# Attention loop of four heads instead of one, with the calls within a slot in a new order

**Trace summary.** How to read it: one execution, slowest core, us unless ns; L and a number is a source line. 1 busy time by engine, 2 the same in 40 slices (tenths; PEclk the granted TensorE clock), 3 DMA queues, 4 the chain that set the end, 5 groups by cost and what they waited for, 6 DMA issues and landing times. The chain is left out here.

```text
span 4544.9 us, 140716 instructions
## 1 busy us (share of the span) xinstructions
PE 4097.2 (90%) x55040; PEld 2764.6 (61%) x55040; DVE 3137.5 (69%) x5498; ACT 2203.9 (48%) x3621; POOL 1464.8 (32%) x2668
## 2 busy tenths in 40 slices
PE   4799989999999999999899999999997888999999
PEld 2566666666666666666666666666665445555555
DVE  3788888888888888888888888888884232222222
ACT  2566565666656666656566665666664101111110
POOL 0344444444444444444444444444453000000000
PEclk8899999999999999999999999999999898999999
DMA  1000010000000000000000000000000000000000
GB/s 32 13 18 17 18 19 15 16 16 17 15 16 17 16 16 16 17 16 19 18 16 16 15 17 15 18 15 16 15 17 8 28 19 29 27 14 23 18 14 18
DMA packets 292776, 79.91 MB, mean 18 GB/s; under 512 B 224736, under 2 KB 286496, under 8 KB 292128
## 3 DMA queue, kind: packets, MB, share of 16 engines
q1 hardware_dynamic: 292128, 70.63, 7.3%
HBM read 55.91 MB, written 14.68 MB: 16 GB/s over the span
## 5 line engine op out<-in xcount | busy, mean ns | idle before, releaser
L999 DVE SCALAR_TENSOR_TENSOR y<-PJ,par,y 128x509 f32<-128x509 f32 (+2 forms) x1152 | 859.3, 746 | 57.9 <-ACT y L1252 30.7
L475 POOL TENSOR_TENSOR kq<-kq,tot 128x512 f32<-128x512 f32 x384 | 434.3, 1131 | 808.7 <-PE SC L614 805.3
L918 DVE TENSOR_TENSOR kq<-kq,tot 128x1024 f32<-128x1024 f32 x384 | 545.3, 1420 | 22.4 <-PE SC L614 21.3
L614 PEld LDWEIGHTS SC<-kq 128*32 128x32 f32 x20480 | 384.3, 115 | 167.8 <-issue 93.7
L614 PE MATMUL SC<-kq 128*32 128x128 f32 x20480 | 449.8, 243 | 40.3 <-DVE kq L896 32.8
L1252 ACT ACTIVATE y<-PJ,par 128x512 f32<-128x512 f32 x384 | 261.8, 682 | 315.3 <-PE PJ L571 313.5
L1603 ACT ACTIVATE e_act_g<-PJ 128x512 f32<-128x512 f32 x144 | 86.0, 597 | 648.6 <-PE PJ L1563 648.6
L475 POOL TENSOR_TENSOR kq<-kq,dec 128x512 f32<-128x512 f32 x64 | 96.1, 1502 | 871.1 <-PE SC L614 871.1
L1619 DVE TENSOR_TENSOR e_mid<-e_act_g,SC 128x512 f32<-128x512 f32 x144 | 99.0, 687 | 397.4 <-PE SC L1563 352.1
L498 POOL TENSOR_TENSOR pr<-lb,xs 64x15 f32<-64x15 f32 (+7 forms) x960 | 314.3, 327 | 181.3 <-DMA lb<-a_dram 116.1
L501 POOL TENSOR_TENSOR xs<-xs,pr 64x15 f32<-64x15 f32 (+7 forms) x960 | 285.1, 297 | 75.3
(11 more groups left out here) (204 smaller groups left out, 8172.2 us busy)
## 6 DMA issues: line engine op xcount, KB each, us to landing
xmc<-x_dram SPq DMA_DIRECT2D x128, 64.0 KB, 2.6
e_up<-in_L_ffn_expert_gate_up SPq DMA_DIRECT2D x16, 512.0 KB, 4.6
w_k<-in_L_attn_wk SPq DMA_DIRECT2D x32, 128.0 KB, 2.3
w_q<-in_L_attn_wq SPq DMA_DIRECT2D x32, 128.0 KB, 2.1
w_v<-in_L_attn_wv SPq DMA_DIRECT2D x32, 128.0 KB, 2.5
wo<-in_L_attn_wo SPq DMA_DIRECT2D x32, 128.0 KB, 2.4
a_dram<-c16b SPq DMA_DIRECT2D x64, 64.0 KB, 2.2
lb<-a_dram SPq DMA_DIRECT2D x64, 64.0 KB, 2.1
```

What stands on the lines that cost most here:

```text
L475: pool.tensor_tensor(kv[:, :, 0, :], kv[:, :, 0, :], bc(up, m), ALU.mult).then_inc(kr_step, 1)
L614: mm = pe.matmul(SC[32 * g:32 * g + 32, o:o + 32 * z], kq[r][:, 2, u, lo:lo + 32], kq[r][:, 0:z, u, lo:lo + 32], start=True, stop=True)
L918: dve.tensor_tensor(qv, qv, low.unsqueeze(1).unsqueeze(3).to_broadcast([128, 2, nb, m]), ALU.mult).then_inc(kq_step, 1)
L999: dve.scalar_tensor_tensor(out=y[u][:, s:], in0=PJ[u][:, 0:S - s], scalar=par[:, TAPS * x + j:TAPS * x + j + 1], in1=y[u][:, s:], op0=ALU. ...
```

**Old kernel.**

| | before |
|---|---|
| median of 3 runs | 4547.63 us (4546.56 to 4548.19) |
| profiled execution, its own time | 4546.85 us |
| its span | 4544.9 us, 140716 instructions |
| PE busy | 4097.2 us (90%) |
| PE weight load busy | 2764.6 us (61%) |
| DVE busy | 3137.5 us (69%) |
| ACT busy | 2203.9 us (48%) |
| POOL busy | 1464.8 us (32%) |
| mean granted TensorE clock | 0.958 of full speed |
| instruction queues (q8, q14) | 7.93 MB and 1.34 MB |

**Reference program.**

```python
q = _short_conv(h @ wq, conv_q)            # 4 taps along the sequence, then silu
k = _short_conv(h @ wk, conv_k)
v = _short_conv(h @ wv, conv_v)
g = -exp(A_log)[:, None] * softplus(h @ f_a @ f_b + dt_bias)
beta = sigmoid(h @ b_w)
q = _l2norm(q) * scale; k = _l2norm(k)
def step(St, inp):                         # along the sequence
    qt, kt, vt, gt, bt = inp
    St = St * exp(gt)[..., None]
    err = einsum('bhk,bhkv->bhv', kt, St)
    St = St + bt[..., None, None] * kt[..., None] * (vt - err)[..., None, :]
    return St, einsum('bhk,bhkv->bhv', qt, St)
og = o * sigmoid(h @ g_a @ g_b)
og = og * rsqrt(mean(og * og) + EPS)
x = x + (og * onorm_w) @ wo
```

**Change tried.** The loop body becomes four heads, that is eight slots, and runs 7 times instead of 29; what is left over stands as straight code behind the loop. Two slots are added at the ends in which no pair is live, so they issue nothing. The calls within a slot are the same on each engine, in a new order on SyncE's queue, TensorE, VectorE and ScalarE; GpSimd's order stays. A wait of ScalarE's `forget` is written with the head's number, and its value is the same.

```diff
--- before.py
+++ after.py
@@ -311,14 +311,9 @@
         ogn_ready, op_done, acc_step = sem("ogn_ready"), sem("op_done"), sem("acc_step")
         gate_done, gate_ready = sem("gate_done"), sem("gate_ready")
         SUBS = 2 + 2 * (SUB - 1)
+        HEADS_PER_LOOP = 4
+        LOOPS = (H - 3) // HEADS_PER_LOOP
         NLEV = len(LEVELS)
-
-        def slots(slot):
-            for i in range(-2, 2):
-                slot(0, i)
-            yield
-            for c in range(5):
-                slot(H - 2, c)
 
         def pair(h, c, d):
 
@@ -327,12 +322,15 @@
             return hh, half, p, (not isinstance(p, int)) or 0 <= p < PAIRS
 
         def run(eng, slot):
-            steps = slots(slot)
-            next(steps)
-            with eng.Fori(1, H - 2) as h:
-                for c in range(2):
-                    slot(h, c)
-            next(steps, None)
+            for i in range(-3, 2):
+                slot(0, i)
+            if LOOPS:
+                with eng.Fori(0, LOOPS) as i:
+                    for c in range(2 * HEADS_PER_LOOP):
+                        slot(i * HEADS_PER_LOOP + 1, c)
+            rest = LOOPS * HEADS_PER_LOOP + 1
+            for c in range(2 * (H - rest) + 2):
+                slot(rest, c)
 
         def tot_of(k):
 
@@ -431,13 +429,13 @@
                 blocks_out(h, c)
                 load_wo(h, c)
                 blocks_in(h, c)
+                inverse_out(h, c, 0)
+                inverse_out(h, c, 1)
                 load_w(h, c, 1)
-                inverse_out(h, c, 0)
                 load_w(h, c, 0)
-                inverse_out(h, c, 1)
                 inverse_in(h, c)
+                load_fb(h, c)
                 load_gb(h, c)
-                load_fb(h, c)
                 load_w(h, c, 2)
 
             run(sp, slot)
@@ -781,49 +779,49 @@
 
             def slot(h, c):
                 merge(h, c, 0)
+                merge(h, c, 1)
+                level(h, c, 0)
+                merge(h, c, 2)
+                out_norm(h, c, 0)
+                out_norm(h, c, 1)
+                merge(h, c, 3)
+                forget(h, c, 0)
+                level(h, c, 1)
+                forget(h, c, 1)
+                project(h, c, 0, 0)
+                level(h, c, 2)
+                merge(h, c, 4)
                 v_rows(h, c, 0)
-                level(h, c, 0)
-                merge(h, c, 1)
-                out_norm(h, c, 0)
-                merge(h, c, 2)
-                out_norm(h, c, 1)
-                level(h, c, 1)
-                forget(h, c, 0)
-                forget(h, c, 1)
-                v_rows(h, c, 1)
-                merge(h, c, 3)
-                level(h, c, 2)
-                project(h, c, 0, 0)
-                merge(h, c, 4)
+                merge(h, c, 5)
                 level(h, c, 3)
-                merge(h, c, 5)
-                out_project(h, c, 0)
                 chain_w(h, c, 0)
                 project(h, c, 0, 1)
-                level(h, c, 4)
+                v_rows(h, c, 1)
                 chain_so(h, c, 0)
                 chain_k(h, c, 1)
+                level(h, c, 4)
+                chain_w(h, c, 1)
+                out_project(h, c, 0)
                 project(h, c, 1, 0)
                 out_project(h, c, 1)
+                chain_so(h, c, 1)
                 level(h, c, 5)
-                chain_w(h, c, 1)
                 project(h, c, 1, 1)
-                chain_so(h, c, 1)
                 out_project(h, c, 2)
+                chain_k(h, c, 2)
                 project(h, c, 2, 0)
-                chain_k(h, c, 2)
+                out_project(h, c, 3)
+                chain_w(h, c, 2)
                 level(h, c, 6)
-                chain_w(h, c, 2)
-                out_project(h, c, 3)
+                project(h, c, 2, 1)
                 chain_so(h, c, 2)
-                project(h, c, 2, 1)
+                gates(h, c, 0)
+                k_rows(h, c, 0)
                 chain_k(h, c, 3)
-                k_rows(h, c, 0)
-                chain_w(h, c, 3)
-                gates(h, c, 0)
-                chain_so(h, c, 3)
                 k_rows(h, c, 1)
                 gates(h, c, 1)
+                chain_w(h, c, 3)
+                chain_so(h, c, 3)
 
             run(pe, slot)
 
@@ -1079,49 +1077,49 @@
             def slot(h, c):
                 expand(h, c)
                 first_scale(h, c)
+                gated(h, c)
+                merged(h, c)
                 chain_r(h, c, 0)
-                gated(h, c)
                 pick(h, c, 0)
-                merged(h, c)
                 params(h, c)
                 scale(h, c, 0)
                 totals(h, c)
+                pick(h, c, 1)
+                scale(h, c, 1)
                 norms(h, c)
-                scale(h, c, 1)
-                pick(h, c, 1)
                 softplus_min(h, c)
-                pick(h, c, 2)
                 scale(h, c, 2)
                 conv(h, c, 0, 0)
+                pick(h, c, 2)
+                chain_w(h, c, 0)
                 pick(h, c, 3)
                 scale(h, c, 3)
+                blocks16(h, c)
+                chain_s(h, c, 0)
+                softplus_max(h, c)
+                chain_r(h, c, 1)
+                conv(h, c, 0, 1)
                 add_output(h, c, 0)
-                chain_w(h, c, 0)
-                blocks16(h, c)
-                softplus_max(h, c)
-                chain_s(h, c, 0)
-                conv(h, c, 0, 1)
                 scale(h, c, 4)
-                chain_r(h, c, 1)
+                chain_w(h, c, 1)
                 add_output(h, c, 1)
+                conv(h, c, 1, 0)
+                chain_s(h, c, 1)
                 pick(h, c, 4)
-                chain_w(h, c, 1)
-                conv(h, c, 1, 0)
                 pick(h, c, 5)
-                chain_s(h, c, 1)
+                chain_r(h, c, 2)
+                add_output(h, c, 2)
                 scale(h, c, 5)
-                add_output(h, c, 2)
-                chain_r(h, c, 2)
                 conv(h, c, 1, 1)
                 chain_w(h, c, 2)
+                conv(h, c, 2, 0)
                 pick(h, c, 6)
                 add_output(h, c, 3)
                 chain_s(h, c, 2)
-                conv(h, c, 2, 0)
+                conv(h, c, 2, 1)
                 chain_r(h, c, 3)
-                conv(h, c, 2, 1)
+                scale(h, c, 6)
                 chain_w(h, c, 3)
-                scale(h, c, 6)
 
             run(dve, slot)
 
@@ -1223,11 +1221,11 @@
                 act.activation(inv[r][:, 1, :], inv[r][:, 0, :], ACT.Exp, scale=0.5).then_inc(inv_step, 1)
 
             def forget(h, c, part):
-                _, r, p, live = pair(h, c, 2)
+                hh, r, p, live = pair(h, c, 2)
                 if not live:
                     return
                 if part == 0:
-                    at(act, par_ready, (p - p % 2) // 2 if isinstance(p, int) else h + 1, 1, 1)
+                    at(act, par_ready, hh, 1, 1)
                     at(act, kr_step, p - 2, NLEV, 1)
                     at(act, kq_step, p - 2, NLEV + 1, 2)
                     at(act, tot_step, p - 2, NLEV, 1)
@@ -1296,40 +1294,40 @@
 
             def slot(h, c):
                 merge(h, c, 0)
-                v_rows(h, c, 0)
                 functions(h, c, 0)
                 out_squares(h, c)
                 merge(h, c, 2)
+                merge(h, c, 1)
                 out_norm(h, c)
-                merge(h, c, 1)
                 forget(h, c, 0)
                 merge(h, c, 3)
                 tap(h, c, 0, 0)
                 merge(h, c, 4)
+                merge(h, c, 5)
+                v_rows(h, c, 0)
+                forget(h, c, 1)
+                inverse_norm(h, c)
+                tap(h, c, 0, 1)
                 v_rows(h, c, 1)
-                inverse_norm(h, c)
-                merge(h, c, 5)
-                forget(h, c, 1)
-                squares(h, c)
-                tap(h, c, 0, 1)
                 forget(h, c, 2)
                 functions(h, c, 1)
                 silu(h, c, 0, 0)
                 tap(h, c, 1, 0)
+                squares(h, c)
                 silu(h, c, 0, 1)
+                tap(h, c, 1, 1)
+                silu(h, c, 1, 0)
                 spread(h, c, 0)
                 spread(h, c, 1)
-                silu(h, c, 1, 0)
-                tap(h, c, 1, 1)
+                tap(h, c, 2, 0)
                 silu(h, c, 1, 1)
-                tap(h, c, 2, 0)
                 tap(h, c, 2, 1)
+                silu(h, c, 2, 0)
+                spread(h, c, 2)
                 k_rows(h, c, 0)
-                spread(h, c, 2)
-                silu(h, c, 2, 0)
+                k_rows(h, c, 1)
                 silu(h, c, 2, 1)
                 functions(h, c, 2)
-                k_rows(h, c, 1)
                 gates(h, c, 0)
                 gates(h, c, 1)
```

**Outcome.** New time over old: 1.0072, so slower.

The changed kernel is slower: 4578.65 us (median of 4 runs, 4577.47 to 4589.62) against 4547.91 us before, a ratio of 1.0072 with a 95% interval of 1.006 to 1.0085. The forecast was 4421 us.

The account below looks back on a forecast made before the run. TensorE was taken to set the pace, busy about nine tenths of every slot and losing most at loop returns. 4548 - 117 (returns) - 10 (new order) = about 4421 us, range 4370 to 4475 us.

Parts of the forecast that it names:

- 22 fewer returns of the loop: At TensorE's loop return: 7 returns left of 29, removing 22 x 5.3 = 117 us, all on the path.
- the new order: Calls within each slot: a small gain of about 0.15 us a slot, 10 us over 64, allowing 1 us a slot either way.
- the second merge now waits for ScalarE's copy: TensorE's slot start: second merge directly follows the first, opening about 0.8 us a slot that the transposes filled before.
- level 0 no longer waits for VectorE's first scale: TensorE's level 0: this wait goes, counted against the new order's losses; no separate size given.
- The price of a return: On TensorE: about 5.3 us, from a 55.6 us slot behind the return against 50.2 us mid-body, hidden by nothing else.
- the middle slot: Slot in the old body's middle, 50.2 us on TensorE, holding the same work as the 55.6 us slot behind the return.
- The strongest way to the other side: New order opens 2.2 us a slot, three unhidden round trips: 141 us, about 4572 us; slower by over 0.2% given 0.04.

**Why the prediction was wrong.**

The prediction was 4421 us: 117 us won by 22 fewer returns of the loop at 5.3 us each, and 10 us won by the new order. The kernel took 4578.65 us. The miss lies in these steps. (A slot is here the time from one first merge of TensorE to the next; a break is idle time of over 0.3 us between two products of the same line; sums are over 58 slots of one execution.)

**The new order was taken as a gain of 10 us; it costs 105 us, and this is the step that turned the sign.** With the body of four heads the old order took 4473.94 us and the new one 4578.65 us; with the one-head body 4546 and 4739 us (the latter in one run). The main cause is TensorE's instruction supply at the slot's start, which runs out, with the slow clock behind it. The new order puts the first two merges side by side, with level 0 (64 more small products) behind them: the merges alone are 384 instructions in 2.6 us, about 9.6 KB per us, where packets of 16 KB land some 4 us apart. The supply runs out in mid-call, for example for 1.73 us in the second merge; all 65 such breaks outside the first merge end 1.2 to 1.6 us after a packet landed. Behind the one of 1.73 us the granted clock stood at 0.57 for 8 us, so that level 0 took 3.64 us where its products took 2.33 us a slot earlier. From the old order to the new one, with four heads, the 58 slots grew by 92 us. Breaks grew by 51 us (46 to 97), waits ahead of the first merge by 7 and idle time in pieces under 0.3 us by 15, while the other waits fell by 11: 62 us more idle time. TensorE's busy time grew by the other 30 us (2792 to 2822) for the same products, and its time at half clock rose by 92 us (99 to 191), which is enough for it (an estimate: half speed for 92 us adds up to 46 us of work time); no run held the clock apart from the breaks.

That the density at the slot's start makes the breaks is shown from both sides. Moving only the second merge directly behind the first, in the old order with four heads, raised the breaks from 46 to 91 us and the time from 4473.94 to 4627.46 us. Putting the transposes and level 0 back between the merges, in the changed kernel (and an output norm ahead of the third merge), lowered the breaks from 97 to 39 us and the half clock from 191 to 85 us. That they are a matter of code and not of data is shown by 128 increments of a semaphore that nobody waits for, ahead of the first slot: they moved the breaks to other calls, changed the length of the slots by their place in the body, and made the 58 slots shorter by 24 us in the old order and by 39 us in the new one (the whole kernel by 10 and 17 us, as the increments themselves put off the first slot by 15 and 17 us). With them the new order is still 99 us slower than the old one, but at 4562 us, of which 17 are that delay, it is about level with the kernel before. So that the order costs some 100 us is firm, and that this made the change 31 us slower, and not about even, is in part luck of where the code lay.

**The prediction weighed the new order by waits for results alone.** There it read the rows well: the second merge now waits for ScalarE's copy, 0.57 us measured where 0.8 us was said; level 0 no longer waits for VectorE's first scale; and the waits for other engines came out nearly even (117 and 106 us). It never asked how many instructions stand next to each other, though the counts x64 and the "issue" waits of the second merge were there to see in the kernel before:

```profile
PE CH L678 <- issue: 18.7, 27, 1.0
```

**The returns were taken at 117 us; the longer body alone won 72 us.** The price of a return, 5.3 us from one pair of slots, was read well: over 29 pairs it is 2 x (52.9 - 50.1) = 5.6 us. What failed is that the rest of a longer body was taken to run like the middle slot. A return is a wait and a slow stretch of the clock behind it (0.53 over 7.2 us after a return of the kernel before), and such a pair can arise wherever TensorE has to wait. With the longer body and the old order it arose in the fifth of the eight slots of each pass, which took 58.0 us instead of 50.1, in the pass looked at with a break of 2.33 us, a VectorE instruction of 3.38 instead of 1.45 us beside GpSimd's multiply, and two falls of the clock. The two are not one cause: with the 128 increments, four of the seven passes had no break there, and VectorE's slow instruction stood in all seven; the four took 53.2 us on average, so some 3 of the 7.9 us would be the collision's (an estimate). In the 58 slots the kernel before has 58 x 2.8 = 162 us above 50.1 us a slot; the four-head body has 7 x 7.9 = 55 us in its fifth slots and 7 x ((52.8 - 50.1) + (51.6 - 50.1)) = 29 us in the two slots at the return, together 84. The difference of 78 us is that of the 58 slots (3067 and 2989).

**The strongest way to the other side was named nearly right in size and wrong in kind.** It said 4572 us by stalls of 2.2 us a slot from three unhidden round trips between engines. That this lies near 4579 is partly luck: it took 141 us for the order, where 105 were measured, and 117 us for the returns, where 72 were. Slots inside the body, away from the return, do take 2.2 us more in the new order (52.3 against 50.1), but chiefly by breaks of the instruction supply and the slow clock behind them. It should have had far more than the 4 chances in 100 given to slower.

**What was tried and did not settle it:** putting back TensorE's slot start alone brought only 28 us (4550.82 us), because two waits for VectorE and ScalarE came up in the place of the breaks (other waits 106 to 175 us). That is still 77 us behind the old order with the same body, with no more breaks than it (39 and 46 us), so the new order also costs by how the engines meet once the breaks are gone; which of the calls on VectorE, ScalarE and SyncE's queue does so was not parted. So the breaks and their clock can't be priced alone by one run: the 28 us are their price less that of the new waits. Which further moves on the other engines would keep both low was not tried. Open too is why VectorE and GpSimd meet in the fifth slot of the four-head body alone.

**What to carry to other kernels.**

Where TensorE runs many small products, count its instructions per us beside its busy time, and see whether the dense runs are parted by calls of few, long instructions (wide products, transposes), which here took the breaks from 97 to 39 us. An "issue" wait in the middle of a run of one line, at a place that repeats with the code, is to be held against the landings of the instruction packets; here each ended 1.2 to 1.6 us behind one. A longer loop body won 72 of 4548 us here with the order kept; read a middle slot at more than one place before taking it for all, and change body and order in two steps, since here the second took back more than the first gave.

**What the runs showed of the hardware.**

- The 16 KB packets of TensorE's instructions came about 4 us apart in dense stretches. In the changed kernel the engine went on 1.2 to 1.6 us after a packet landed, in each of 65 breaks of up to 2.5 us outside the first merge, most of them in slots with no return near.
- TensorE's clock fell to half behind idle stretches of only 1.7 to 3 us: 0.57 over 8 us behind the break of 1.73 us, 0.53 over 7.2 us behind a return. It did not fall behind every one: a break of 1.97 us in level 0 of the slot at 848 us left it at 1.00. The Trainium skill, "TensorE: Matmul & The Clock Gate", section "HAM oscillation — how this bites in real kernels", tells of the same pattern for waits on transfers, in which each group starts cold; here late instructions do it.
- VectorE's scale of 128x1024 took 3.38 us when it started together with GpSimd's 128x1024 multiply, and that multiply took 2.34 us; where the multiply ran beside other work of VectorE it took 3.35 us and the scale 1.45 us. The Trainium skill, "GPSIMD Engine Reference", section "Key points", says that GpSimd shares its SBUF interfaces with VectorE and contends with VectorE instructions that have two SBUF inputs, as this scale has; the trace agrees. In the slow pairing the multiply had started first (898.47 against 898.52 us), in the usual one the scale (844.45 against 844.78 us). In three kernels with four heads and the old order (one of them with the second merge moved), in each of which the two overlap in 62 slots, the multiply started first, by 0.03 to 0.05 us, in 7, and took 2.34 to 2.35 us and the scale 3.37 to 3.40 us; in the other 55 the scale started first, by 0.31 to 0.45 us, and took 1.43 to 1.57 us and the multiply 3.34 to 3.37 us.
- Moving unchanged code by 128 instructions made 58 slots of some 3000 us shorter by 24 us in one order and by 39 us in the other.
